# Cross attention on one core: fixed PSUM slots, a new order of the cycle, and one 129-column matmul for values high, ones and values low

## The chip, the cores and the metric

The kernel runs on one core of a Trainium2 chip. Its time is the device time of one execution in microseconds, and the median of several runs is given. "Matmul" stands for an instruction of TensorE, with its weight load as an instruction of its own.

## The reference, cut to what matters

A block of a perceiver: cross attention from 512 queries to 8192 keys, causal self attention over the 512 rows, and a layer of eight experts. The change is in the first part:

```python
q = layernorm(x) @ Wq                      # 512 x 1024, 16 heads of 64
k, v = ctx @ Wk, ctx @ Wv                  # ctx 8192 x 384
sim = einsum('bhid,bhjd->bhij', q, k) * 64 ** -0.5
out = einsum('bhij,bhjd->bhid', softmax(sim), v)
x = x + out @ Wo + bo
```

## The kernel before

Every float32 operand is split into two float16 halves, high and low, and a product is taken as high x high + high x low + low x high. Heads go in 8 pairs, keys in 32 blocks of 256, so there are 256 (pair, block) cycles, numbered c, with j = c modulo 32. Keys and values are projected from the context anew for each pair.

In one cycle TensorE (`cycle(c)` under `block.tensor`) does:

- `scores`, twice (L347 to L353): 128 keys x 512 queries for both heads, 8 matmuls of 512 columns on 64 rows each, two side by side. The last two subtract the row of maxima.
- `maxima`, twice (L337): a rough product of queries and keys, 35 blocks ahead, from which VectorE reduces the largest value of each query (`reduce_maxima`, L600). This gives the row of maxima of the next pair.
- `weigh`, twice (L377 to L381): probabilities times values, for two heads and four query blocks of 128, three matmuls each. `VT` holds for each head 129 columns: values high (64), a column of ones, values low (64). The matmuls are probabilities high x (values high, ones), 65 columns; probabilities high x values low, 64 columns, added onto the same 64 output columns; probabilities low x (values high, ones), 65 columns.
- `project_keys` (L314), 38 blocks ahead, 9 matmuls of 256 columns, and `project_values` (L326), one block ahead, 18 of 128.

ScalarE takes the exponentials (`exp`, L527), copies them to float16 (`probabilities_high`, L534) and the keys to their high half (`keys_high`, L498). GpSimd forms the low half of the probabilities (L294). VectorE forms the low keys (`keys_low`, L573), both halves of the values (`values`, L591 and L593), reduces the maxima, and at j = 1 divides the finished output of the pair before by its sums (`normalise`, L626 and L629). At j = 28 it takes the whole maximum of the next pair (L606, L611), and TensorE turns it into a row at j = 30 (`max_row`). At j = 12 and j = 20 ScalarE and VectorE split the projection weights of a coming pair (`weights_high`, L482, and `weights_low`, L559).

PSUM has three slots of two banks and `pv`, where the output adds up. The slots rotate: `role(i, c)` is slot (i - c) modulo 3. In cycle c, role 0 takes the first scores and later the second maxima, role 1 the second scores and later keys and values, role 2 the first maxima. Each engine runs its own list in written order, and waits on semaphores of the others. The exponentials go to a ring of three float32 buffers (`P32_RING`), so that each waits for GpSimd to be done with the one three before it; the float16 halves have rings of four.

For c below 0 `early_cycle` fills the key ring; from c = 218 no keys are left to project, and from c = 221 no maxima. These last cycles are called short.

Of the kernel before, what the change touches and what calls it, by code (L numbers as in the profile page):

```python
# [21 lines left out]
P = 128  # L22
D = 512
T = 512
# [93 lines left out]
def cross_attention(nc, a, keep):  # L118
# [20 lines left out]
    with ExitStack() as ctx:  # L139
# [20 lines left out]
        O_view = O[:, :, 0:QT * (DH + 1)].rearrange("p h (q n) -> p h q n", n=DH + 1)  # L160
# [26 lines left out]
        def role(i, c):  # L187

            return slot[(i - c) % S_SLOTS]
# [4 lines left out]
        def has_v(c):  # L194
            return 0 <= c + 1 < BLOCKS
# [24 lines left out]
        with nc.Block() as block:  # L220
# [77 lines left out]
            def _(pe):  # L298
# [67 lines left out]
                def weigh(k):  # L366
# [6 lines left out]
                    v = VT[:, k % (2 * V_RING)]  # L373
                    for h in range(2):
                        for q in range(QT):
                            cols = slice(h * T + q * P, h * T + (q + 1) * P)
                            nc.tensor.matmul(O_view[:, h, q, :], ph[:, k % P_RING, cols], v[:, h, 0:DH + 1],  # L377
                                             start=(kb == 0 and q == 0), stop=False, skip_group_check=True)
                            nc.tensor.matmul(O_view[:, h, q, 0:DH], ph[:, k % P_RING, cols], v[:, h, DH + 1:VW],  # L379
                                             start=False, stop=False, skip_group_check=True)  # L380
                            i = nc.tensor.matmul(O_view[:, h, q, :], PL[:, k % P_RING, cols], v[:, h, 0:DH + 1],  # L381
                                                 start=False, stop=(kb == 2 * NBLOCK - 1), skip_group_check=True)
                    i.then_inc(pv_done, 1)

                def early_cycle(c):

                    if has_m(c):
                        for n in range(2):
# [6 lines left out]
                            if c == -1 and n == 1:  # L395
                                pe.wait_ge(mr_set, 1)
                            maxima(unit, role(2 + n, c))
                    if has_r(c):
                        pe.wait_ge(m_red, 2 * (c + M_AHEAD) + 1)
                        max_row(0, role(2, c))  # L400
# [10 lines left out]
                    if has_v(c):  # L411
                        pe.wait_ge(m_red, 2 * (c + M_AHEAD))
                        project_values(c + 1, role(1, c)[:, 1])
# [12 lines left out]
                def cycle(c):  # L426
                    p, j = at_pair(c)
                    if has_s(c):
# [3 lines left out]
                        if has_m(c - 1):  # L432
                            pe.wait_ge(m_red, 2 * (c - 1 + M_AHEAD) + 1)
                        else:
                            pe.wait_ge(v_done, c)
                        if has_r(c - 1):
                            pe.wait_ge(mr_set, p + 2)
                        scores(c, 0, role(0, c))
                        if has_m(c - 1):
                            pe.wait_ge(m_red, 2 * (c - 1 + M_AHEAD) + 2)  # L440
                        else:
                            pe.wait_ge(exp_done, 2 * c - 1)
                        scores(c, 1, role(1, c))
                    if has_m(c):
                        pe.wait_ge(k_lo, min(c + K_AHEAD, BLOCKS))
                        pe.wait_ge(v_done, c + 1)
                        maxima(2 * (c + M_AHEAD), role(2, c))
                        pe.wait_ge(exp_done, 2 * c + 1)
                        maxima(2 * (c + M_AHEAD) + 1, role(0, c))
                    if c >= 2:  # L450
                        weigh(2 * c - 3)
                    if j != 1 and 1 <= c <= BLOCKS:
                        weigh(2 * c - 2)
                    if has_r(c):
                        if has_m(c):
                            pe.wait_ge(m_red, 2 * (c + M_AHEAD) + 1)
                        else:
                            pe.wait_ge(v_done, c + 1)
                        max_row(p + 1, role(2, c))
                    if has_k(c) or has_v(c):  # L460
                        pe.wait_ge(exp_done, 2 * c + 2)
                    if has_k(c):
                        project_keys(c + K_AHEAD, role(1, c)[:, 0])
                    if has_v(c):
                        project_values(c + 1, role(1, c)[:, 1])
                    if j == 1 and c <= BLOCKS:
                        weigh(2 * c - 2)
# [8 lines left out]
            def _(act):  # L476
# [59 lines left out]
                def cycle(c):  # L536
                    exp(2 * c, role(0, c))
                    exp(2 * c + 1, role(1, c))
                    probabilities_high(2 * c)
                    if has_k(c):  # L540
                        keys_high(c + K_AHEAD, role(1, c)[:, 0])
# [14 lines left out]
            def _(dve):  # L556
# [66 lines left out]
                def normalise(p):  # L623

                    dve.wait_ge(pv_done, 2 * NBLOCK * (p + 1))
                    nc.vector.reciprocal(rec[:], O_view[:, :, :, DH]).then_inc(o_rec, 1)  # L626
                    dve.wait_ge(o_rec, p + 1)
                    for h in range(2):
                        i = nc.vector.tensor_tensor(o_all[:, p, :, h * DH:(h + 1) * DH], O_view[:, h, :, 0:DH],  # L629
                                                    rec[:, h].unsqueeze(2).to_broadcast([P, QT, DH]), ALU.mult)  # L630
                    i.then_inc(o_norm, 1)

                def early_cycle(c):
                    g = c + K_AHEAD
                    if has_m(c):
                        for n in range(2):
                            reduce_maxima(2 * (c + M_AHEAD) + n, role(2 + n, c))
# [7 lines left out]
                    row_and_weights(c)  # L645

                def row_and_weights(c):
# [3 lines left out]
                    if has_r(c):  # L651
                        set_rows(p + 1, role(2, c))
# [750 lines left out]
```

## Time and profile before

| | |
|---|---|
| median of 3 runs | 2087.42 us (2082.76 to 2087.95) |
| the profiled execution | 2086.07 us, span 2084.3 us |
| TensorE busy in the span | 1938.7 us (93%), 26364 matmuls |
| VectorE, ScalarE, GpSimd busy | 1202.6, 1312.4, 1172.1 us |
| mean granted clock of TensorE | 0.973 of 2.4 GHz |

Times of the trace count from the first instruction of the span. Matmul records overlap, since a matmul is recorded until its last result is written; their starts show the true spacing. Each record of weight loads (PEld) has its own line.

### The profile page before, as it was taken

Reading aid. Unit: us, or ns where it says so; the run is one execution under the profiler, and the core shown is the slowest. Engines: PE = TensorE matmul, PEld = TensorE weight load, DVE = VectorE, ACT = ScalarE, POOL = GpSimd, SP = SyncE. Lnnn points to the kernel's source line nnn. Section 1 sums busy time; section 2 is a strip of 40 time slices with the busy share of each in tenths; the row PEclk is TensorE's granted clock in tenths of the full one; section 3 lists DMA queues with packets and bytes.
Section 4 is the critical chain, followed back from the end, with each engine's and each line's share of the span. In section 5 each row is a group of like instructions: output and inputs, shape, how many; then the busy total and the mean of one; then the engine's idle time right before and its main releaser. Section 6 shows DMA issues by size and latency. Waiting matters only on the chain. (4 is left out here: it accounts for less than half of the span.)

```text
span 2084.3 us, 59712 instructions
## 1 busy us (share of the span) xinstructions
PE 1938.7 (93%) x26364; PEld 1291.2 (62%) x26364; DVE 1202.6 (58%) x1758; ACT 1312.4 (63%) x1603; POOL 1172.1 (56%) x576
## 2 busy tenths in 40 slices
PE   6879999999999999999999999999999987768998
PEld 3446666766766676667666766776677753454444
DVE  5885656656655665566566666665531126576453
ACT  5647666666676666666667666666788825564442
POOL 4426667666676666666666766766789940120000
PEclk9999999999999999999999999999999999788999
DMA  6300000000000000000000000000003100004310
GB/s 213 106 5 2 6 6 2 2 6 6 3 2 6 6 2 6 6 2 3 6 6 2 2 6 2 2 2 2 2 23 103 39 2 18 4 2 142 121 60 21
DMA packets 32172, 49.83 MB, mean 24 GB/s; under 512 B 2728, under 2 KB 18216, under 8 KB 31920
## 3 DMA queue, kind: packets, MB, share of 16 engines
q1 hardware_dynamic: 31920, 46.06, 6.9%
q8 instruction: 208, 3.41, 0.7%
q14 instruction: 44, 0.36, 0.1%
HBM read 43.96 MB, written 1.05 MB: 22 GB/s over the span
## 5 line engine op out<-in xcount | busy, mean ns | idle before, releaser
L294 POOL TENSOR_TENSOR pl<-p,ph 128x1024 f16<-128x1024 f32 x512 | 1089.2, 2131 | 476.1 <-ACT ph L534 476.1
L600 DVE TENSOR_REDUCE cmx<-slot 128x2 f32<-128x1024 f32 x512 | 603.7, 1221 | 251.9 <-PE slot L337 251.9
L527 ACT ACTIVATE p<-slot 128x1024 f32<-128x1024 f32 x512 | 496.4, 1021 | 167.3 <-PE slot L353 167.3
L534 ACT ACTIVATE ph<-p 128x1024 f16<-128x1024 f32 x512 | 535.5, 1054 | 0.0
L377 PEld LDWEIGHTS pv<-vt,ph 128*128 128x128 f16 x4096 | 378.5, 97 | 71.3 <-issue 52.5
L377 PE MATMUL pv<-vt,ph 128*128 128x65 f16 x4096 | 413.6, 195 | 3.0 <-POOL pl L294 3.0
L379 PE MATMUL pv<-vt,ph 128*128 128x64 f16 x4096 | 412.0, 196 | 0.0
L381 PE MATMUL pv<-vt,pl 128*128 128x65 f16 x4096 | 410.6, 194 | 0.0
L381 PEld LDWEIGHTS pv<-vt,pl 128*128 128x128 f16 x4096 | 383.2, 100 | 0.0
L379 PEld LDWEIGHTS pv<-vt,ph 128*128 128x128 f16 x4096 | 382.6, 98 | 0.0
L326 PE MATMUL slot<-w_hl,store 128*128 128x128 f16 x4608 | 299.6, 219 | 0.3 <-ACT p L527 0.3
L326 PEld LDWEIGHTS slot<-w_hl,store 128*128 128x128 f16 x4608 | 276.9, 98 | 5.8 <-ACT p L527 0.5
L498 ACT ACTIVATE k_high<-slot 128x256 f16<-128x256 f32 x218 | 83.7, 384 | 297.9 <-PE slot L314 297.9
L314 PE MATMUL slot<-store,w_hl 128*128 128x256 f16 x1962 | 253.1, 275 | 1.0 <-ACT p L527 1.0
L337 PE MATMUL slot<-k_high,queries_then_o 64*128 64x512 f16 x1024 | 194.2, 384 | 57.3 <-DVE vt L593 31.5
L573 DVE SCALAR_TENSOR_TENSOR k_low<-slot,k_high 128x256 f16<-128x256 f32 x218 | 92.3, 423 | 202.7 <-ACT k_high L498 201.9
L347 PE MATMUL slot<-queries_then_o,k_high 64*128 64x512 f16 x1024 | 196.9, 381 | 0.4 <-DVE max_rows L619 0.4
L353 PE MATMUL slot<-max_rows,unit_rows 64*128 64x512 f16 x1024 | 194.2, 376 | 0.0
L349 PE MATMUL slot<-queries_then_o,k_low 64*128 64x512 f16 x1024 | 194.2, 376 | 0.0
L351 PE MATMUL slot<-queries_then_o,k_high 64*128 64x512 f16 x1024 | 194.2, 376 | 0.0
L591 DVE TENSOR_SCALAR vt<-slot 128x256 f16<-128x256 f32 x256 | 109.0, 426 | 147.1 <-PE slot L326 147.0
L314 PEld LDWEIGHTS slot<-store,w_hl 128*128 128x128 f16 x1962 | 178.5, 99 | 21.2 <-ACT p L527 1.6
(180 smaller groups left out, 1723.9 us busy)
## 6 DMA issues: line engine op xcount, KB each, us to landing
store<-in_ctxT SPq DMA_DIRECT2D x32, 384.0 KB, 3.8
store<-in_L_ffn_w_in SPq DMA_DIRECT2D x8, 1024.0 KB, 7.5
store<-in_L_ffn_w_out SPq DMA_DIRECT2D x8, 1024.0 KB, 5.5
store<-in_L_xattn_Wo SPq DMA_DIRECT2D x1, 2048.0 KB, 9.0
w_raw<-in_wk_pairs SPq DMA_DIRECT2D x8, 192.0 KB, 2.4
w_raw<-in_wv_pairs SPq DMA_DIRECT2D x8, 192.0 KB, 2.3
p<-in_x SPq DMA_DIRECT2D x1, 1024.0 KB, 5.5
k_high<-in_L_xattn_Wq SPq DMA_DIRECT2D x1, 1024.0 KB, 9.0
```

Source lines behind the costliest of these rows:

```text
L294: nc.gpsimd.tensor_tensor(PL[:, k % P_RING], p32[:, k % P32_RING], ph[:, k % P_RING], ALU.subtract).then_inc(pl_ready, 1)
L314: i = nc.tensor.matmul(W[:, 0:BLOCK], w_hl[:, p % 2, 0, w, k, :], C[:, b, z, k, :], start=(k == 0 and (w, z) == (0, 0)), stop=(k == CT - 1 ...
L326: i = nc.tensor.matmul(W[:, n * P:(n + 1) * P], C[:, b, z, k, n * P:(n + 1) * P], w_hl[:, p % 2, 1, w, k, :], start=(k == 0 and (z, w) == ...
L337: i = nc.tensor.matmul(W[:, h, :], Q[rows, p, 0, q * P:(q + 1) * P], KH[rows, k_cols(p * NBLOCK + 2 * g, 2 * BLOCK)], start=True, stop=True)
L347: nc.tensor.matmul(W[:, h, :], KH[rows, cols], Q[rows, p, 0, :], start=True, stop=False)
L349: nc.tensor.matmul(W[:, h, :], KL[rows, cols], Q[rows, p, 0, :], start=False, stop=False)
L377: nc.tensor.matmul(O_view[:, h, q, :], ph[:, k % P_RING, cols], v[:, h, 0:DH + 1], start=(kb == 0 and q == 0), stop=False, skip_group_chec ...
L379: nc.tensor.matmul(O_view[:, h, q, 0:DH], ph[:, k % P_RING, cols], v[:, h, DH + 1:VW], start=False, stop=False, skip_group_check=True)
L381: i = nc.tensor.matmul(O_view[:, h, q, :], PL[:, k % P_RING, cols], v[:, h, 0:DH + 1], start=False, stop=(kb == 2 * NBLOCK - 1), skip_grou ...
L527: nc.scalar.activation(p32[:, k % P32_RING], W[:].rearrange("p h n -> p (h n)"), ACT.Exp, scale=EXP_SCALE).then_inc(exp_done, 1)
L534: nc.scalar.activation(ph[:, k % P_RING], p32[:, k % P32_RING], ACT.Copy).then_inc(ph_ready, 1)
L600: nc.vector.tensor_reduce(cmx[:, p % 2, :, 2 * (b % 2) + unit % 2, b // 2], W[:], X_AXIS, ALU.max).then_inc(m_red, 1)
```

## The change

It has three parts.

1. The slots are fixed: `SA` takes the first scores and then keys and values, `SB` the second scores and the row of maxima, `MAX` both maxima. The early cycles take their slots in turn by the number of the maxima.
2. The order of a cycle on TensorE is now: first maxima, first scores, second scores, second maxima, keys, values, both weighings of the block before. The values are those of the cycle's own block, no longer of the next. `keys_high` on ScalarE stands ahead of both copies of the probabilities. VectorE takes low keys and values at the end of the cycle, behind both reductions, where they stood at the start of the next.
3. In `weigh`, for three of the four query blocks, probabilities high meet all 129 columns of `VT` in one matmul, so that the products with values low stand in 64 output columns of their own. The fourth query block is as before, since a bank of 512 has no room for more (3 x 129 + 65 = 452). `normalise` adds the two parts up: two copies, two additions and four multiplies in place of two multiplies.

```diff
-        O_view = O[:, :, 0:QT * (DH + 1)].rearrange("p h (q n) -> p h q n", n=DH + 1)
+        O_wide = O[:, :, 0:(QT - 1) * VW].rearrange("p h (q n) -> p h q n", n=VW)
+        O_sums = O[:, :, DH:DH + (QT - 1) * VW + 1:VW]
+        O_last = O[:, :, (QT - 1) * VW:(QT - 1) * VW + DH + 1]
...
                     for h in range(2):
-                        for q in range(QT):
+                        for q in range(QT - 1):
                             cols = slice(h * T + q * P, h * T + (q + 1) * P)
-                            nc.tensor.matmul(O_view[:, h, q, :], ph[:, k % P_RING, cols], v[:, h, 0:DH + 1], ...)
-                            nc.tensor.matmul(O_view[:, h, q, 0:DH], ph[:, k % P_RING, cols], v[:, h, DH + 1:VW], ...)
-                            i = nc.tensor.matmul(O_view[:, h, q, :], PL[:, k % P_RING, cols], v[:, h, 0:DH + 1], ...)
+                            nc.tensor.matmul(O_wide[:, h, q, :], high[:, cols], v[:, h, :], ...)
+                            nc.tensor.matmul(O_wide[:, h, q, 0:DH + 1], low[:, cols], v[:, h, 0:DH + 1], ...)
+                        cols = slice(h * T + (QT - 1) * P, (h + 1) * T)
+                        nc.tensor.matmul(O_last[:, h, :], high[:, cols], v[:, h, 0:DH + 1], ...)
+                        nc.tensor.matmul(O_last[:, h, 0:DH], high[:, cols], v[:, h, DH + 1:VW], ...)
+                        i = nc.tensor.matmul(O_last[:, h, :], low[:, cols], v[:, h, 0:DH + 1], ...)
...
@@ block.tensor @@
                 def cycle(c):
                     p, j = at_pair(c)
+                    unit = 2 * (c + M_AHEAD)
+                    if has_m(c):
+                        pe.wait_ge(k_hi, (unit // 4) * 2 + 2)
+                        pe.wait_ge(m_red, unit)
+                        maxima(unit, MAX)
                     if has_s(c):
...
+                        if has_k(c - 1):
+                            pe.wait_ge(k_lo, c + K_AHEAD)
+                        if c == 0:
+                            pe.wait_ge(m_red, unit)
+                        pe.wait_ge(v_done, c)
+                        scores(c, 0, SA)
                         if has_r(c - 1):
                             pe.wait_ge(mr_set, p + 2)
+                        pe.wait_ge(exp_done, 2 * c)
+                        scores(c, 1, SB)
                     if has_m(c):
+                        pe.wait_ge(m_red, unit + 1)
+                        maxima(unit + 1, MAX)
+                    if has_v(c):
                         pe.wait_ge(exp_done, 2 * c + 1)
+                        if has_k(c):
+                            project_keys(c + K_AHEAD, SA[:, 0])
+                        project_values(c, SA[:, 1])
+                    if has_r(c):
+                        pe.wait_ge(exp_done, 2 * c + 2)
+                        max_row(p + 1, SB)
+                    if 1 <= c <= BLOCKS:
                         weigh(2 * c - 2)
+                        weigh(2 * c - 1)
...
@@ block.scalar @@
                 def cycle(c):
-                    exp(2 * c, role(0, c))
-                    exp(2 * c + 1, role(1, c))
+                    exp(2 * c, SA)
+                    exp(2 * c + 1, SB)
+                    if has_k(c):
+                        keys_high(c + K_AHEAD, SA[:, 0])
                     probabilities_high(2 * c)
-                    if has_k(c):
-                        keys_high(c + K_AHEAD, role(1, c)[:, 0])
                     probabilities_high(2 * c + 1)
...
@@ block.vector @@
                 def normalise(p):
                     dve.wait_ge(pv_done, 2 * NBLOCK * (p + 1))
+                    nc.vector.reciprocal(rec[:], O_sums).then_inc(o_rec, 1)
                     for h in range(2):
+                        nc.vector.tensor_copy(o_sum[:, h], O_wide[:, h, :, DH + 1:VW]).then_inc(o_rec, 1)
+                    dve.wait_ge(o_rec, 5 * p + 3)
+                    for h in range(2):
+                        nc.vector.tensor_tensor(o_sum[:, h], O_wide[:, h, :, 0:DH], o_sum[:, h], ALU.add).then_inc(o_rec, 1)
+                    dve.wait_ge(o_rec, 5 * p + 5)
+                    for h in range(2):
+                        cols = slice(h * DH, (h + 1) * DH)
+                        nc.vector.tensor_tensor(o_all[:, p, 0:QT - 1, cols], o_sum[:, h],
+                                                rec[:, h, 0:QT - 1].unsqueeze(2).to_broadcast([P, QT - 1, DH]), ALU.mult)
+                        i = nc.vector.tensor_scalar(o_all[:, p, QT - 1, cols], O_last[:, h, 0:DH],
+                                                    rec[:, h, QT - 1:QT], None, ALU.mult)
...
                  def cycle(c):
-                    if c >= 1 and has_k(c - 1):
-                        keys_low(c - 1 + K_AHEAD, role(1, c - 1)[:, 0])
-                    if has_v(c - 1):
-                        values(c, role(1, c - 1)[:, 1])
                     if has_m(c):
-                        reduce_maxima(2 * (c + M_AHEAD), role(2, c))
+                        reduce_maxima(2 * (c + M_AHEAD), MAX)
                     if has_o(c):
                         normalise(p - 1)
                     if has_m(c):
-                        reduce_maxima(2 * (c + M_AHEAD) + 1, role(0, c))
-                    row_and_weights(c)
+                        reduce_maxima(2 * (c + M_AHEAD) + 1, MAX)
+                    if has_k(c):
+                        keys_low(c + K_AHEAD, SA[:, 0])
+                    if has_v(c):
+                        values(c, SA[:, 1])
+                    row_and_weights(c, SB)
```

## Rows read from the trace of the kernel before

**Rows 1.** Busy time by stage: bounds, length, each engine's busy us, clock, DMA.

```profile
156.15:1508.39 1352.24, 1312.32 (x20571) 929.54 (x20569) 831.61 (x1134) 915.03 (x1093) 920.37 (x433) 0.99 0.01 4
...
1523.57:1675.31 151.74, 150.96 (x2798) 108.65 (x2797) 32.33 (x74) 129.68 (x136) 143.00 (x69) 1.00 0.18 57
```

**Rows 2.** Timeline of one main cycle: start, duration, engine, line, tile, count.

```profile
1002.60 0.39 PE L347 MATMUL slot<-queries_then_o,k_high 64*128 64x512 f16 x2
...
1003.67 1.94 ACT L527 ACTIVATE p<-slot 128x1024 f32<-128x1024 f32 x2 [0.65 <-PE slot L353]
...
1004.33 0.81 PE L337 MATMUL slot<-k_high,queries_then_o 64*128 64x512 f16 x4
1004.75 0.10 PEld L337 LDWEIGHTS slot<-k_high,queries_then_o 64*128 64x128 f16 x2 [0.53 <-ACT p L527]
1004.75 2.36 DVE L600 TENSOR_REDUCE cmx<-slot 128x2 f32<-128x1024 f32 x2 [1.17 <-PE slot L337]
...
1005.08 0.20 PE L377 MATMUL pv<-vt,ph 128*128 128x65 f16 x1
...
1006.56 1.14 PE L314 MATMUL slot<-store,w_hl 128*128 128x256 f16 x9
...
1007.54 1.17 PE L326 MATMUL slot<-w_hl,store 128*128 128x128 f16 x18
1007.74 0.38 ACT L498 ACTIVATE k_high<-slot 128x256 f16<-128x256 f32 x1 [1.18 <-PE slot L314]
1008.02 1.05 ACT L534 ACTIVATE ph<-p 128x1024 f16<-128x1024 f32 x1
1008.15 0.42 DVE L573 SCALAR_TENSOR_TENSOR k_low<-slot,k_high 128x256 f16<-128x256 f32 x1 [1.04 <-ACT k_high L498]
...
1008.64 0.39 PE L347 MATMUL slot<-queries_then_o,k_high 64*128 64x512 f16 x2
...
1008.74 0.43 DVE L591 TENSOR_SCALAR vt<-slot 128x256 f16<-128x256 f32 x1 [0.16 <-PE slot L326]
...
1009.14 2.13 POOL L294 TENSOR_TENSOR pl<-p,ph 128x1024 f16<-128x1024 f32 x1 [0.37 <-ACT ph L534]
```

**Rows 3.** View of waits, 800 to 1200: total us, times, longest.

```profile
PEld slot L337 <- ACT p L527: 32.0, 60, 0.5
```

**Rows 4.** Timeline of the main loop's first cycle.

```profile
146.16 1.94 ACT L527 ACTIVATE p<-slot 128x1024 f32<-128x1024 f32 x2 [0.48 <-PE slot L353]
...
148.16 1.16 PE L314 MATMUL slot<-store,w_hl 128*128 128x256 f16 x9 [0.52 <-ACT p L527]
```

**Rows 5.** Timeline of a cycle with a weight split.

```profile
623.37 0.51 ACT L482 ACTIVATE w_hl<-w_raw 128x384 f16<-128x384 f32 x1
...
623.92 2.17 DVE L559 SCALAR_TENSOR_TENSOR w_hl<-w_raw,w_hl 128x384 f16<-128x384 f32 x1 [2.40 <-ACT w_hl L482]
...
627.36 0.61 PE L337 MATMUL slot<-k_high,queries_then_o 64*128 64x512 f16 x4 [2.42 <-DVE vt L593]
```

**Rows 6.** TensorE over the 13 split cycles, one window each: length, busy, clock.

```profile
222.60:231.10 8.50, 6.08 (x99) 1.00 0.10 25
273.40:283.10 9.70, 7.28 (x96) 0.82 0.07 22
```

**Rows 7.** Instruction groups by form, 800 to 1200: busy us, mean ns.

```profile
L600 DVE TENSOR_REDUCE cmx<-slot 128x2 f32<-128x1024 f32 x127 | 149.9, 1221 | 72.7 <-PE slot L337 72.7
...
L611 DVE TENSOR_SCALAR m<-cm 128x8 f16<-128x8 f32 x2 | 2.7, 1326 | 0.1
...
L629 DVE TENSOR_TENSOR queries_then_o<-pv,rec 128x256 f32<-128x256 f32 x4 | 1.5, 419 | 0.1
```

**Rows 8.** Timeline of a short cycle near the loop's end.

```profile
1666.49 0.39 PE L347 MATMUL slot<-queries_then_o,k_high 64*128 64x512 f16 x2
...
1669.80 1.17 PE L326 MATMUL slot<-w_hl,store 128*128 128x128 f16 x18
...
1670.90 0.39 PE L347 MATMUL slot<-queries_then_o,k_high 64*128 64x512 f16 x2
```

More of the change, by code:

```diff
@@ L185, in cross_attention, with early_slot @@
         Q_AFTER = {1: 0, 3: 1, 6: 2, 9: 3, 12: 4, 15: 5, 18: 6, 21: 7}
-        def role(i, c):
-            return slot[(i - c) % S_SLOTS]
+        SA, SB, MAX = slot
+        def early_slot(unit):
+            return slot[unit % S_SLOTS]
         def has_k(c):
@@ L194, in has_v @@
         def has_v(c):
-            return 0 <= c + 1 < BLOCKS
+            return 0 <= c < BLOCKS
         def has_m(c):
@@ L373, in weigh @@
                     v = VT[:, k % (2 * V_RING)]
+                    high, low = ph[:, k % P_RING], PL[:, k % P_RING]
                     for h in range(2):
-                        for q in range(QT):
+                        for q in range(QT - 1):
                             cols = slice(h * T + q * P, h * T + (q + 1) * P)
-                            nc.tensor.matmul(O_view[:, h, q, :], ph[:, k % P_RING, cols], v[:, h, 0:DH + 1],
+                            nc.tensor.matmul(O_wide[:, h, q, :], high[:, cols], v[:, h, :],
                                              start=(kb == 0 and q == 0), stop=False, skip_group_check=True)
[L379 to L382, printed above, removed]
+                            nc.tensor.matmul(O_wide[:, h, q, 0:DH + 1], low[:, cols], v[:, h, 0:DH + 1],
+                                             start=False, stop=(kb == 2 * NBLOCK - 1), skip_group_check=True)
+                        cols = slice(h * T + (QT - 1) * P, (h + 1) * T)
+                        nc.tensor.matmul(O_last[:, h, :], high[:, cols], v[:, h, 0:DH + 1],
+                                         start=False, stop=False, skip_group_check=True)
+                        nc.tensor.matmul(O_last[:, h, 0:DH], high[:, cols], v[:, h, DH + 1:VW],
+                                         start=False, stop=False, skip_group_check=True)
+                        i = nc.tensor.matmul(O_last[:, h, :], low[:, cols], v[:, h, 0:DH + 1],
+                                             start=False, stop=(kb == 2 * NBLOCK - 1), skip_group_check=True)
                     i.then_inc(pv_done, 1)
@@ L394, in early_cycle @@
                                 pe.wait_ge(m_red, unit - 2)
-                            if c == -1 and n == 1:
+                            if has_r(c - 1):
                                 pe.wait_ge(mr_set, 1)
-                            maxima(unit, role(2 + n, c))
+                            maxima(unit, early_slot(unit))
                     if has_r(c):
-                        pe.wait_ge(m_red, 2 * (c + M_AHEAD) + 1)
-                        max_row(0, role(2, c))
+                        pe.wait_ge(m_red, 2 * (c + M_AHEAD))
+                        max_row(0, early_slot(2 * (c + M_AHEAD) + 2))
                     g = c + K_AHEAD
```

47 lines of the change are left out of this document (5 added, 42 removed).

## The prediction

> **What bounds the kernel now.** I read the busy time by stage first, to find the stage that the change touches. From the first scores of block 2 to those of block 218 the main loop takes 1352.24 us, and after the last key block a short form of it takes 151.74 us [rows 1]. The rest is work that the edit does not touch, or some 20 us around the ends of the loop. TensorE is busy nearly all of both stages, but its records overlap, so I read the timeline for the real spacing.
>
> One cycle of the main loop runs from the matmul at 1002.60 to the same one at 1008.64, 6.04 us [rows 2]. TensorE goes through it as follows. Two sets of scores, eight pairs of 512 columns, take 1.73 (1002.60 to 1004.33), so 0.216 a pair. Then come a maxima pair (0.216), a wait that ends at 1004.75, and the second pair. The 48 weighing matmuls start at 1005.08, 0.11 after the pair's 0.216 is over. They take 1.48, the keys 0.98, and the 18 value matmuls and the step to the next scores 1.10. I call such a step between matmuls on 64 rows and on 128 rows a turn. Two things are left for a new order: the wait (1004.55 to 1004.75, 0.20) and the turns (about 0.10 each). The view of waits names what ends the first: the maxima wait for the exponential that reads their slot, 60 times in 400 us [rows 3]. The other engines have gaps of their own, so TensorE's order and its waits set the cycle.
>
> **Columns or loads.** The nine key matmuls cost 109 ns each for 256 columns at 2.4 GHz (106.7 ns), so 2.3 ns come on top of the columns [rows 2]. By that, 65, 64 and 65 columns should cost 29.4 + 29.0 + 29.4 = 87.8 ns. The measured triple is 1.48/16 = 92.3 ns. The surplus of 4.5 ns looks like weight loads that cannot quite keep up with so few columns; with 129 columns in front they have time. I price the new pair at 56.1 + 29.4 = 85.5 ns, a gain of 6.8 ns. Bounds: nothing gained (0), or only the one gap saved (2.3). There are 12 such pairs per cycle, so the weighing goes from 1.48 to 1.40 us (bounds 1.48 and 1.40). The columns, 1552 for each weighing, stay the same; 12 of 48 instructions go. The row of before is nearer to columns than to instructions: 18 matmuls of 128 columns take 1.10 with a turn, 56 ns each, about twice the short ones.
>
> The Trainium skill (TensorE: Matmul & The Clock Gate, LDWEIGHTS) gives a load's time as its columns divided by 1.2, which is 107 ns for 128; by that alone 12 loads fewer would be worth over a microsecond a cycle. Its loads here start 31 ns apart, so the trace doesn't agree with that as a spacing.
>
> **The new cycle.** I put the new order on the old durations, from the start (0) of the first maxima. Maxima 0.22, scores A to 1.08, scores B to 1.95, maxima 2 to 2.16. The keys wait for the exponential of slot A. It is done 2.15 after the scores began (1002.60 to the load at 1004.75 that waited for it [rows 2]), so at 2.37: a wait of 0.21, in which the turn is hidden. That a key matmul behind such a wait needs no turn on top is shown at the loop's start: it began at 148.16, 0.06 after the exponentials' record ended at 148.10 [rows 4]. Keys end at 3.35, values at 4.35 (1.10 less the turn), weighing at 5.75, turn to 5.85. That is 0.19 less than 6.04: the wait and one turn were 0.20 + 0.11 and are 0.21 now, so 0.10 there, and 0.08 in the weighing (rounding makes up the rest). If the turn came on top after all, the cycle would be 5.95.
>
> Does anything end later than these? VectorE: a reduction starts 0.42 after its maxima pair (1004.33 to 1004.75) and lasts 1.2, so maxima 1 is reduced at 1.64, before maxima 2 asks for the slot at 1.95. The second runs from 2.36 to 3.58. Keys high starts 0.20 behind the keys, at 3.55, keys low 0.41 later, 3.96 to 4.39. The values start 0.20 behind their matmuls, at 4.55, and end 0.88 later, 5.43 (two instructions of 0.43 and a step). The next scores A, at 5.85 + 0.22 = 6.07, wait for both: some 0.5 to spare. ScalarE: the exponentials start 1.07 after scores A, at 1.29 and 2.2. Keys high now stands before the first copy of the probabilities, which so begins at 3.83 (0.28 behind, [rows 2]). GpSimd starts 1.12 behind that (1008.02 to 1009.14), at 4.95, and ends at 7.1; the next cycle's second exponential, which needs that buffer, begins at 5.85 + 2.2 = 8.05. Some 0.9 to spare. Those covers hide the move of keys low and values to the end of VectorE's cycle. The removed look-ahead of the values costs nothing while they hold.
>
> 216 cycles x (-0.19) = **-41.0**, and three cycles without keys -0.6.
>
> **Weight splits.** 216 x 6.045 = 1305.7, so the stage holds 46.5 us more than its plain cycles. 13 cycles have a VectorE split of new projection weights. One such [rows 5]: ScalarE's part at 623.37, VectorE's 2.17 from 623.92, then keys low and values, and TensorE stands idle for 2.42 until 627.36. Of the 13, five cost 2.4 us over a plain cycle. Eight show a granted clock of 0.82 or 0.83 over the whole cycle, where the others have 1.00 [rows 6], and cost 3.9; TensorE idled before its clock fell to 1.2 GHz. Together 5 x 2.4 + 8 x 3.9 = 43. Now the split follows the values at the cycle's end. ScalarE reaches its part at 5.74 (behind two copies of 1.05 that overlap by 0.1), VectorE's runs from 6.29 (0.55 later) and ends at 8.46; the next overlaps it by 0.08. The reduction of maxima 1 so ends at 9.60, and maxima 2, ready at 5.85 + 1.95 = 7.80, starts at 9.73: 1.9 idle, 1.8 of it lost. 13 x 1.8 = 24. How often the clock falls behind a shorter idle no row shows; between 0 and 13 times 1.5 I take 5, that is 7.5. Sum 31.5: **-11.5** (bounds -19 and +1).
>
> The Trainium skill (TensorE: Matmul & The Clock Gate, HAM oscillation) has it that waits for data drop the array to half rate; the eight rows at 0.82 or 0.83 agree with it.
>
> **What it adds.** (a) Normalising: 1.0 us before (two multiplies of 0.42 and a reciprocal). Interpolating between 256 elements in 0.42 [rows 7] and 1024 in 1.22 [rows 7], 192 take 0.35. Six such, two of 64 and the reciprocal, overlapped and with their waits, come to 2.6. It stands between the two reductions, so the second ends at 5.45, keys low at 5.85 and values at 6.75: scores A start 0.8 late. It used to be covered by a weighing put off to the cycle's end. Six times, with maxima around it: +4.5. In the short cycles it ends before the values. After the last weighing nothing covers it: +1.6. (b) The whole maximum has an instruction of 1.33 [rows 7]; with the short reduction ahead of it I take 1.6. It now falls behind the values, so the next reduction of maxima 1 ends at 8.2 and maxima 2 starts 0.55 late: 6 x 0.55 = +3. (c) The row of maxima costs its eight matmuls on either side: 0. (d) Late start of the loop: the first values are no longer projected ahead, but one weighing more is done early: 0. Together **+9.1**.
>
> **Short cycles.** Without maxima and keys TensorE had no wait: from the scores at 1666.49 over the weighing and the values at 1669.80 to the next scores at 1670.90 [rows 8] a cycle is 4.41, and it is busy for 150.96 of the stage's 151.74 us [rows 1]. Now the values stand straight behind the scores and wait for exponential A, at 2.15; values end at 3.15, weighing at 4.55, turn to 4.66: 0.25 more. 34 x 0.25 = +8.5. The stage holds 151.74 - 34 x 4.41 = 1.8 us of extras, of which about 1.2 go. **+7.3**. GpSimd, 4.26 for two differences of 2.13 [rows 2], stays below 4.66.
>
> Sum: -41.0 - 0.6 - 11.5 + 9.1 + 7.3 = -36.7. The profiled execution took 2086.07 us, of which 2084.3 is span; so **2049.4**. Its own time is 1.35 below the median of the three runs (2087.42) and inside their spread. I predict 2049.5.
>
> **Rivals.**
> 1. The forecast: wait moved to the keys, one turn hidden, 6.8 ns per pair. 58 in 100, range 2041 to 2060.
> 2. The 129-column matmul gains nothing, the pair costs 92 ns like the triple: 251 cycles x 0.08 = +20, 2070. For it: no row has 129 columns. Against: key and value rows follow the columns. 14 in 100.
> 3. The turn follows the wait: 218 x 0.10 = +22, 2071. Against: [rows 4]. 5 in 100.
> 4. The clock: if all 13 splits drop it, +12, 2061; if none does, 2042. 8 in 100.
> 5. Both 2 and 3: the cycle stays at 6.03, and 2049.4 + 42 = 2091; the change does not do what it says. 4 in 100.
> 6. Each load and matmul costs the same, whatever the columns: 12 x 30.8 ns = 0.37 a cycle in place of 0.08, 251 x 0.29 = 73 less, 1976. Against: 56 and 109 ns for 128 and 256 columns. 4 in 100. The Trainium skill's load time, above, would speak for it.
> 7. Slower: a new ring through GpSimd. Keys high, keys low, values and the next scores A now stand in line behind exponential B, and that waits for GpSimd's difference of the cycle before. It has 0.9 to spare there, and the values 0.5 behind it. Were the ring 1.6 longer (0.9 and 0.5 to use up the covers, 0.19 to lose the gain), it would decide. At 6.15 a cycle: 216 x 0.105 = 23, plus 9.1 + 7.3 - 11.5 = 5, so 2114. 7 in 100.
>
> Faster by over 0.3% (about what a measurement of this kernel tells from no change): 1, 2, 3, 4 and 6, 0.89; within 0.3%: 0.03, from case 5; slower: 0.08, from 7 and the rest of 5. Range 2036 to 2072: it holds 1 to 4, about 85 in 100; its upper end is the bound of one unknown cost, its lower end a clock that never falls and a cycle 0.03 shorter.
>
> **What the profile after would show.** A main cycle of 5.85; keys that wait 0.2 for the exponential; 36 weighing matmuls in 1.40; 13 idle times of 1.9; short cycles of 4.66 with values waiting 0.3; cycles with a normalisation 0.8 longer. The prediction fails if the first scores wait for values or keys low in plain cycles, if 36 matmuls take 1.48, or if the second exponential waits for GpSimd.

## The result and the profile after

| | before | after |
|---|---|---|
| median | 2085.66 us (4 runs, 2082.76 to 2087.95) | 2033.82 us (4 runs, 2032.85 to 2038.52) |
| profiled execution | 2086.07 us, span 2084.3 | 2034.62 us, span 2032.8 |
| mean granted clock | 0.973 | 0.982 |

The ratio is 0.9761, with a 95% interval of 0.9749 to 0.9773. The kernel became faster, as forecast, but by 51.8 us where 36.7 were worked out, and 2033.8 lies below the range (2036 to 2072). Something in the sum is missing. The tables of busy time, by engine and by stage, for the kernel after; the stages are the same two as in [rows 1], 216 main cycles and 34 short ones:

```profile
PE 1895.7 (93%) x23292; PEld 1284.3 (63%) x23292; DVE 1225.6 (60%) x1806; ACT 1313.0 (65%) x1603; POOL 1167.3 (57%) x576
```

```profile
155.51:1446.25 1290.74, 1269.57 (x17978) 921.48 (x17976) 849.82 (x1171) 916.08 (x1093) 915.50 (x433) 1.00 0.01 4
...
1460.74:1622.20 161.46, 151.45 (x2392) 108.40 (x2390) 35.91 (x80) 130.17 (x137) 143.71 (x69) 1.00 0.17 53
```

The main stage lost 61.5 us (1352.24 before), the short one gained 9.7 (151.74). I set this against the prediction's terms. A main cycle on the timeline of the kernel after, the counterpart of [rows 2]:

```profile
1016.05 0.39 PE L342 MATMUL slot<-k_high,queries_then_o 64*128 64x512 f16 x2
...
1016.28 0.38 PE L352 MATMUL slot<-queries_then_o,k_high 64*128 64x512 f16 x2
...
1017.35 1.94 ACT L528 ACTIVATE p<-slot 128x1024 f32<-128x1024 f32 x2 [1.25 <-PE slot L358]
...
1018.01 0.38 PE L342 MATMUL slot<-k_high,queries_then_o 64*128 64x512 f16 x2
1018.43 1.16 PE L319 MATMUL slot<-store,w_hl 128*128 128x256 f16 x9
...
1019.42 1.17 PE L331 MATMUL slot<-w_hl,store 128*128 128x128 f16 x18
1019.62 0.38 ACT L499 ACTIVATE k_high<-slot 128x256 f16<-128x256 f32 x1 [0.33 <-PE slot L319]
1019.90 1.99 ACT L535 ACTIVATE ph<-p 128x1024 f16<-128x1024 f32 x2
1020.04 0.43 DVE L574 SCALAR_TENSOR_TENSOR k_low<-slot,k_high 128x256 f16<-128x256 f32 x1 [0.38 <-ACT k_high L499]
1020.62 0.43 DVE L592 TENSOR_SCALAR vt<-slot 128x256 f16<-128x256 f32 x1 [0.16 <-PE slot L331]
1021.03 2.13 POOL L299 TENSOR_TENSOR pl<-p,ph 128x1024 f16<-128x1024 f32 x1 [1.59 <-ACT ph L535]
1021.09 0.42 DVE L594 SCALAR_TENSOR_TENSOR vt<-slot,vt 128x256 f16<-128x256 f32 x1
1021.94 0.39 PE L342 MATMUL slot<-k_high,queries_then_o 64*128 64x512 f16 x2
```

From 1016.05 to 1021.94 it is 5.89 us. The second maxima pair starts at 1018.01 and has streamed by 1018.22; the keys wait until 1018.43, as forecast, for the exponential. VectorE's and ScalarE's instructions stand where the prediction put them, within 0.1. So the plain cycle is understood, and is even 0.04 longer than predicted. The surprise is in the 13 cycles with a weight split. One of them, in the kernel after (the counterpart of [rows 5]):

```profile
219.13 4.54 POOL L299 TENSOR_TENSOR pl<-p,ph 128x1024 f16<-128x1024 f32 x2 [1.67 <-ACT ph L535]
...
219.90 0.51 ACT L483 ACTIVATE w_hl<-w_raw 128x384 f16<-128x384 f32 x1
...
220.44 1.24 DVE L560 SCALAR_TENSOR_TENSOR w_hl<-w_raw,w_hl 128x384 f16<-128x384 f32 x1 [0.83 <-ACT w_hl L483]
...
221.60 1.21 DVE L601 TENSOR_REDUCE cmx<-slot 128x2 f32<-128x1024 f32 x1
...
222.87 0.39 PE L342 MATMUL slot<-k_high,queries_then_o 64*128 64x512 f16 x2 [0.72 <-DVE cmx L601]
```

VectorE's part, the same instruction on the same 128 x 384 elements, lasts 1.24 us, not 2.17. In all 13 such cycles:

```profile
L560 DVE SCALAR_TENSOR_TENSOR w_hl<-w_raw,w_hl x16: 544/1235/1235, 3.7 to 1369.1; 128x384 f16<-128x384 f32 x16
```

(1235 ns is the median; the shortest are those of the fill, where GpSimd had nothing to do.) TensorE idles for 0.88 (from 221.99, where the scores have streamed, to 222.87), each cycle costs 0.78 over a plain one, and the granted clock, the column before the last two, stays at 1.00 over all 13 (the first and the last; [rows 6] has the same view before):

```profile
220.04:226.70 6.66, 5.94 (x86) 4.24 (x83) 4.87 (x6) 4.58 (x6) 4.53 (x3) 1.00 0.12 32
...
1368.70:1375.40 6.70, 5.99 (x88) 4.27 (x87) 4.87 (x6) 4.60 (x6) 4.57 (x3) 1.00 0.00 0
```

The GpSimd row beside VectorE's instruction tells more. In the kernel after, GpSimd's first difference began at 219.13 and took 2.13, so it ended at 221.26, and VectorE's part ended at 221.68, 0.41 later. Before, in the cycle of [rows 5], GpSimd did this:

```profile
623.55 2.13 POOL L294 TENSOR_TENSOR pl<-p,ph 128x1024 f16<-128x1024 f32 x1 [0.38 <-ACT ph L534]
```

It ended at 625.68, and VectorE's part (623.92 + 2.17 = 626.09) again 0.41 later. That is the theory to test: a VectorE instruction with two inputs in SBUF waits for GpSimd's running instruction, and its recorded duration holds the wait.

### The profile page after: what moved, and what is told of

Read it like the earlier page. It is cut to its first block and busy times, and to the rows that moved or that the text cites. A ratio compares the mean times of both kernels' runs of the same rounds, so it can differ in the third digit from the quotient of the medians.

```text
span 2032.8 us, 53835 instructions
## 1 busy us (share of the span) xinstructions
PE 1895.7 (93%) x23292; PEld 1284.3 (63%) x23292; DVE 1225.6 (60%) x1806; ACT 1313.0 (65%) x1603; POOL 1167.3 (57%) x576
## 5 line engine op out<-in xcount | busy, mean ns | idle before, releaser
L601 DVE TENSOR_REDUCE cmx<-slot 128x2 f32<-128x1024 f32 x512 | 623.7, 1224 | 316.9 <-PE slot L342 316.9
L535 ACT ACTIVATE ph<-p 128x1024 f16<-128x1024 f32 x512 | 510.9, 1050 | 0.0
L383 PE MATMUL pv<-vt,ph 128*128 128x129 f16 x3072 | 373.7, 220 | 3.9 <-POOL pl L299 2.7
L385 PE MATMUL pv<-vt,pl 128*128 128x65 f16 x3072 | 366.9, 193 | 0.0
L383 PEld LDWEIGHTS pv<-vt,ph 128*128 128x128 f16 x3072 | 280.5, 97 | 5.1 <-POOL pl L299 4.3
L385 PEld LDWEIGHTS pv<-vt,pl 128*128 128x128 f16 x3072 | 278.4, 98 | 0.0
L319 PEld LDWEIGHTS slot<-store,w_hl 128*128 128x128 f16 x1962 | 174.2, 98 | 127.8 <-ACT p L528 106.1
L388 PE MATMUL pv<-vt,ph 128*128 128x65 f16 x1024 | 199.5, 195 | 0.0
L390 PE MATMUL pv<-vt,ph 128*128 128x64 f16 x1024 | 199.1, 194 | 0.0
L392 PE MATMUL pv<-vt,pl 128*128 128x65 f16 x1024 | 196.7, 192 | 0.0
L574 DVE SCALAR_TENSOR_TENSOR k_low<-slot,k_high 128x256 f16<-128x256 f32 x218 | 92.5, 424 | 79.1 <-ACT k_high L499 79.1
```

The lines of the kernel that those rows point to most:

```text
L319: i = nc.tensor.matmul(W[:, 0:BLOCK], w_hl[:, p % 2, 0, w, k, :], C[:, b, z, k, :], start=(k == 0 and (w, z) == (0, 0)), stop=(k == CT - 1 ...
L383: nc.tensor.matmul(O_wide[:, h, q, :], high[:, cols], v[:, h, :], start=(kb == 0 and q == 0), stop=False, skip_group_check=True)
L385: nc.tensor.matmul(O_wide[:, h, q, 0:DH + 1], low[:, cols], v[:, h, 0:DH + 1], start=False, stop=(kb == 2 * NBLOCK - 1), skip_group_check= ...
L388: nc.tensor.matmul(O_last[:, h, :], high[:, cols], v[:, h, 0:DH + 1], start=False, stop=False, skip_group_check=True)
L390: nc.tensor.matmul(O_last[:, h, 0:DH], high[:, cols], v[:, h, DH + 1:VW], start=False, stop=False, skip_group_check=True)
L392: i = nc.tensor.matmul(O_last[:, h, :], low[:, cols], v[:, h, 0:DH + 1], start=False, stop=(kb == 2 * NBLOCK - 1), skip_group_check=True)
```

## The experiments

Theory A is the one above. The rivals: B, the missing gain comes from the wide matmul; C, the split has a duration of its own and the new order hides more of it. Ratios are to the kernel before, run on the same chip between them.

**1 and 2. The two halves of the change, each alone.** The first puts the wide weighing and its normalisation into the kernel before. The second puts the weighing and normalisation of before into the kernel after.

The first, on the kernel before, cut; the rest of it is `weigh` and `normalise` as in the kernel after:

```diff
-        O_view = O[:, :, 0:QT * (DH + 1)].rearrange("p h (q n) -> p h q n", n=DH + 1)
+        O_wide = O[:, :, 0:(QT - 1) * VW].rearrange("p h (q n) -> p h q n", n=VW)
...
```

> The kernel before with the 129-column weighing and the longer normalisation alone; slots and order as before. Theory A (the matmul is worth what its columns and loads cost, about 0.06 us a cycle by the trace of after): 251 x 0.06 = 15 less, the six covered normalisations now push the second reduction and cost about 1 us each, the last one 1.6 more: about 2078 against 2086, the plain cycle 5.98 against 6.04, and the 13 weight splits still idle TensorE for 2.4 us. Rival B (the extra gain of the change comes from the wide matmul, fewer loads being worth 0.12 or more a cycle): 2055 or less.

> The kernel after with the weighing and the normalisation of before. Theory A (order and slots carry the change, and with them the shorter weight splits): plain cycle 5.95, short cycle 4.75, splits idle TensorE 0.8 to 0.9, about 2045. Rival B (wide matmul): 2065 or more.

Measured: wide alone 2113.46 us, ratio 1.0127 (1.0094 to 1.016), slower, by 0.9 to 1.6%. Order alone 2038.13, ratio 0.9781 (0.9765 to 0.9798). B is out: the order carries the change. In the first kernel the plain cycle is 5.995 in place of 6.043, so the wide matmul gains 0.048 a cycle. Its 13 splits still cost 42.9 us in sum (43.1 before). But the cycle that normalises takes 10.3 us and the one behind it 7.7. The granted clock is 0.76 and 0.87 over these two; TensorE is busy for 6.69 of the first one's 10.30:

```profile
557.20:567.50 10.30, 6.69 (x77) 4.78 (x77) 8.75 (x14) 3.34 (x6) 4.98 (x3) 0.76 0.01 2
567.50:575.20 7.70, 7.70 (x93) 4.71 (x89) 3.63 (x5) 5.19 (x6) 3.59 (x2) 0.87 0.00 0
```

VectorE and GpSimd in the first of them:

```profile
558.63 0.21 DVE L635 RECIPROCAL rec<-pv 128x8 f32<-128x8 f32 x1
558.75 0.57 DVE L637 COPY o_sum<-pv 128x192 f32<-128x192 f32 x2
559.26 4.33 POOL L297 TENSOR_TENSOR pl<-p,ph 128x1024 f16<-128x1024 f32 x2 [1.41 <-ACT ph L543]
559.36 0.62 DVE L640 TENSOR_TENSOR o_sum<-pv,o_sum 128x192 f32<-128x192 f32 x2
560.01 1.60 DVE L644 TENSOR_TENSOR queries_then_o<-o_sum,rec 128x192 f32<-128x192 f32 x1
561.54 0.27 DVE L646 TENSOR_SCALAR queries_then_o<-pv,rec 128x64 f32<-128x64 f32 x1
561.73 2.07 DVE L644 TENSOR_TENSOR queries_then_o<-o_sum,rec 128x192 f32<-128x192 f32 x1
...
563.92 1.21 DVE L609 TENSOR_REDUCE cmx<-slot 128x2 f32<-128x1024 f32 x1
```

The two multiplies of `o_sum` by `rec`, both in SBUF, last 1.60 and 2.07 us for 192 elements; the additions, of which one input is in PSUM, take 0.62 for two, though GpSimd is at work all the while. Each multiply ends 0.22 after one of GpSimd's instructions does. I had expected 1 us for this; the miss is the same one as in the prediction. In the second kernel the main cycle is 5.938, and its 13 splits cost 0.71 to 0.72 each: the shorter split came with the order, not with the matmul.

**3. GpSimd's instruction cut short in the kernel before.** In the 13 cycles with a split the second difference is taken over 64 of 1024 columns; part of the low halves is left out.

```diff
+                    p, j = at_pair(k // 2)
+                    n = 64 if k % 2 and (j == 20 and p + 2 < PAIRS or j == 12 and p + 1 < PAIRS) else 2 * T
-                    nc.gpsimd.tensor_tensor(PL[:, k % P_RING], p32[:, k % P32_RING], ph[:, k % P_RING],
+                    nc.gpsimd.tensor_tensor(PL[:, k % P_RING, 0:n], p32[:, k % P32_RING, 0:n], ph[:, k % P_RING, 0:n],
```

> The kernel before, with 13 of the 512 differences on GpSimd (the second of each cycle with a weight split) taken over 64 of 1024 columns only, which leaves out part of the low halves of the probabilities. Theory A (VectorE's split, with two inputs in SBUF, is held until GpSimd's running instruction ends, so that 2.17 us are 1.76 of waiting and 0.41 of work): the split lasts 0.55, each such cycle costs about 0.8 over a plain one in place of 2.4 or 3.9, the clock no longer falls behind them, 33 us less, about 2053. Rival C (the split simply takes 2.17, and the new order hides more of it): nothing changes, 2086.

Measured: 2052.75 us, ratio 0.9847 (0.9831 to 0.9863), where A said 2053. VectorE was not touched, and its instruction went from 2.17 to 0.56:

```profile
224.40 0.31 POOL L296 TENSOR_TENSOR pl<-p,ph 128x64 f16<-128x64 f32 x1 [0.38 <-ACT ph L536]
...
224.77 0.56 DVE L561 SCALAR_TENSOR_TENSOR w_hl<-w_raw,w_hl 128x384 f16<-128x384 f32 x1 [2.40 <-ACT w_hl L484]
```

Each split now costs 0.77 over a plain cycle in place of 2.4 or 3.9, and no cycle of the main loop behind one has a lower clock. The whole main stage is 33.1 us shorter (1352.24 to 1319.16) with every plain cycle at 6.043 as before.

**4. ScalarE's part of the split earlier, in the kernel after.** Theory A makes a forecast here that looks odd: the instruction gets longer and nothing changes.

```diff
                     exp(2 * c + 1, SB)
+                    weights_high(c)
                     if has_k(c):
                         keys_high(c + K_AHEAD, SA[:, 0])
                     probabilities_high(2 * c)
                     probabilities_high(2 * c + 1)
-                    weights_high(c)
```

> The kernel after, with ScalarE's part of the weight split ahead of the keys' high half, some 2.4 us earlier; VectorE's part stays where it is, at the end of its cycle. Theory A (held by GpSimd): VectorE starts it about 0.85 earlier, it lasts 2.05 in place of 1.235 and ends at the same moment as before, with GpSimd's instruction plus 0.41, so TensorE's idle time and the total stay as in the kernel after, about 2034. Rival C (it has a duration of its own, and the wait for ScalarE's part decides): it starts 0.85 earlier and ends 0.85 earlier, the 0.78 that each of the 13 cycles costs is gone, about 2024.

Measured: 2035.86 us, ratio 0.9761 (0.9745 to 0.9778), the ratio of the kernel after. The split's VectorE part:

```profile
221.05 4.54 POOL L299 TENSOR_TENSOR pl<-p,ph 128x1024 f16<-128x1024 f32 x2 [1.67 <-ACT ph L535]
221.46 2.15 DVE L560 SCALAR_TENSOR_TENSOR w_hl<-w_raw,w_hl 128x384 f16<-128x384 f32 x1
```

It lasts 2.15 now, and each of the 13 cycles still costs 0.78. A duration of its own (C) would have made each cheaper by that much.

**5. The split in GpSimd's gap, in the kernel after.** ScalarE's part as in the fourth, and VectorE's ahead of the keys' low half.

```diff
                     if has_m(c):
                         reduce_maxima(2 * (c + M_AHEAD) + 1, MAX)
+                    weights_low(c)
                     if has_k(c):
                         keys_low(c + K_AHEAD, SA[:, 0])
```

> The kernel after, with both parts of the weight split moved: ScalarE's between the exponentials and the keys' high half, VectorE's between the second reduction and the keys' low half. There the trace of after has GpSimd idle for about 1.5 us. Theory A (held by GpSimd only): VectorE's part lasts 0.55 in place of 1.235, TensorE doesn't wait for it, the 13 cycles cost 0 to 0.1 over a plain one in place of 0.78, 10 us less, about 2024. Rival C (a duration of 1.2 or more of its own): it pushes keys low and values by more than their 0.5 to spare, and about 0.7 a cycle stays: 2033.

Measured: 2022.34 us, ratio 0.9707 (0.969 to 0.9723). The instruction stands between two of GpSimd's, and takes 0.56:

```profile
213.30 4.21 POOL L299 TENSOR_TENSOR pl<-p,ph 128x1024 f16<-128x1024 f32 x2 [1.67 <-ACT ph L535]
...
217.33 0.52 ACT L483 ACTIVATE w_hl<-w_raw 128x384 f16<-128x384 f32 x1
...
217.89 0.56 DVE L560 SCALAR_TENSOR_TENSOR w_hl<-w_raw,w_hl 128x384 f16<-128x384 f32 x1
...
219.19 4.21 POOL L299 TENSOR_TENSOR pl<-p,ph 128x1024 f16<-128x1024 f32 x2 [1.67 <-ACT ph L535]
```

The 13 cycles cost 0.06 us over plain ones, in sum.

**6. The short cycles: weighing first, values in the free slot.** With `short(c)` for a cycle with scores but no maxima (cut):

```diff
+                    if short(c) and j != 1:
+                        weigh(2 * c - 2)
+                        weigh(2 * c - 1)
+                    if short(c):
...
+                        project_values(c, MAX[:, 1])
...
```

> The kernel after, with the 35 short cycles in the order scores, weighing, values, the values in the slot that the maxima no longer use. If the wait of the values for the first exponential is what made them longer, they take 4.35 (the 4.41 of before less the 0.05 of the wide weighing) in place of 4.69: 33 x 0.33 = 11 less, about 2023. If something else did (GpSimd, which needs 4.26 for two differences and their gaps), 4.5 to 4.69.

Measured: 2048.2 us, ratio 0.9831 (0.9815 to 0.9848), slower than the kernel after. The short cycle is 5.07, outside both forecasts, and the reason stands in the middle of the weighing:

```profile
1501.55 2.14 POOL L302 TENSOR_TENSOR pl<-p,ph 128x1024 f16<-128x1024 f32 x1
...
1503.02 0.19 PE L395 MATMUL pv<-vt,pl 128*128 128x65 f16 x1
...
1503.74 0.23 PE L386 MATMUL pv<-vt,ph 128*128 128x129 f16 x1 [0.54 <-POOL pl L302]
```

I had moved both weighings of a block ahead of the values; the second now asks for GpSimd's second difference before it is ready. In the kernel before it ran a cycle later.

**7. Wide weighing alone, with another normalisation.** As the first, but no instruction with two tensors in SBUF: the low part (PSUM) times `rec`, then per query block high part (PSUM) times a scalar plus that. Against the first experiment's kernel, cut:

```diff
...
-                        nc.vector.tensor_tensor(o_all[:, p, 0:QT - 1, cols], o_sum[:, h], rec[...]..., ALU.mult)
+                        for q in range(QT - 1):
+                            nc.vector.scalar_tensor_tensor(out=o_all[:, p, q, cols], in0=O_wide[:, h, q, 0:DH],
+                                                           scalar=rec[:, h, q:q + 1], in1=o_sum[:, h, q], op0=ALU.mult,
+                                                           op1=ALU.add)
```

> The first experiment (order and slots of before, wide weighing) with a normalisation whose instructions have at most one tensor in SBUF each: the low part times the reciprocals, then the high part times a reciprocal plus that. Theory A (its two multiplies with both inputs in SBUF were held behind GpSimd, which made the normalisation 5.4 us long and the wide matmul alone slower than nothing): it lasts 2.5 to 3, the cycle of the normalisation costs 1.5 to 2.5 over a plain one in place of 4.3, the one behind it nothing in place of 1.7, about 2085. Rival D (it is the number of instructions, not the hold): it stays at 2105 or more.

Measured: 2080.31 us, ratio 0.9992 (0.9973 to 1.001), where the first had 1.0127: some 30 us less. The normalisation has two more instructions and takes 2.5 us in place of 5.4, with GpSimd at work beside it:

```profile
351.27 0.21 DVE L635 RECIPROCAL rec<-pv 128x8 f32<-128x8 f32 x1
351.52 0.62 DVE L638 TENSOR_TENSOR o_sum<-pv,rec 128x192 f32<-128x192 f32 x2
351.91 4.22 POOL L297 TENSOR_TENSOR pl<-p,ph 128x1024 f16<-128x1024 f32 x2 [1.40 <-ACT ph L543]
352.17 0.67 DVE L645 SCALAR_TENSOR_TENSOR queries_then_o<-pv,rec,o_sum 128x64 f32<-128x64 f32 x3
...
352.95 0.66 DVE L645 SCALAR_TENSOR_TENSOR queries_then_o<-pv,rec,o_sum 128x64 f32<-128x64 f32 x3
...
353.72 1.22 DVE L609 TENSOR_REDUCE cmx<-slot 128x2 f32<-128x1024 f32 x1
```

Its cycle costs 0.9 over a plain one in place of 4.3. So D is out. By the starts of the scores, 250 shorter cycles gain 11.7 us and the seven normalisations inside the loop cost 6.7; over the whole kernel the ten runs (2074.94 to 2093.68) don't tell it from the kernel before.

**8. Several moves together, on the kernel after.** Fifth, sixth and seventh, and the whole maximum in the same gap. (What the expectation calls the third is the seventh here.)

> The two experiments before on the kernel after together, with the normalisation of the third and the whole maximum taken in the same gap of GpSimd as the weight split. Theory A: 10 less for the splits, 11 for the short cycles, 2 for the whole maximum, 1 to 3 for the normalisations: 2008 to 2011. If the moves stand in each other's way, 2015 or more.

Measured: 2032.94 us, ratio 0.975 (0.9733 to 0.9766). The fault of the sixth came along (short cycles 5.07); the splits cost nothing, and the whole maximum and the normalisation save 3 us over the main stage.

**9. One head of a weighing ahead of the keys**, on the fifth.

```diff
+                        if has_m(c) and c >= 1 and j != 1:
+                            weigh(2 * c - 2, (0,))
                         pe.wait_ge(exp_done, 2 * c + 1)
                         if has_k(c):
                             project_keys(c + K_AHEAD, SA[:, 0])
...
-                        weigh(2 * c - 2)
+                        weigh(2 * c - 2, (1,) if has_m(c) and j != 1 else (0, 1))
```

> The kernel of the split in the gap (2022), with one head of the first weighing (18 matmuls fewer behind, 9 of 36 moved) ahead of the keys, where TensorE waits for the first exponential. If that wait of 0.205 is real idle time and nothing else comes due, it is filled, the turn of 0.10 shows again, and the cycle is 5.78 in place of 5.887: 205 x 0.10 = 21 less, about 2001. If the values, 0.25 later, hold up the next scores (0.5 to spare by the prediction), 2010 or more.

Measured: 2003.79 us, ratio 0.9614 (0.9598 to 0.963). The cycle is 5.777: the wait before the keys is gone and the turn of 0.10 is back. The other cycles cost 5.6 us more than in the fifth; the one behind the whole maximum, for one, takes 6.62 in place of 6.27.

**10 and 11. The lag given back, and everything together.** In the short cycles `weigh(2 * c - 3)` and `weigh(2 * c - 2)` ahead of the values in the free slot; the tenth with the moves of the eighth, the eleventh with that of the ninth besides.

```diff
+                    if short(c):
+                        if short(c - 1):
+                            weigh(2 * c - 3)
+                        if j != 1:
+                            weigh(2 * c - 2)
...
+                        project_values(c, MAX[:, 1])
...
```

> The kernel of the split in the gap, the new normalisation and the whole maximum in the gap, and the short cycles once more: weighing ahead of the values in the free slot, but with the second weighing of a block one cycle later, as in the kernel before. In the first try both weighings stood behind GpSimd's second difference (36 matmuls in 2.1 us with a gap inside, cycle 5.07). If that lag is what it lacked, the short cycle is 4.36, 11 less than 4.69, and the whole about 2008; if not, 5.07 again and 2033.

> The two experiments before in one kernel. If their gains add up (21 and 13 from 2022): about 1988.

Measured: 2012.74 us, ratio 0.9651 (0.9635 to 0.9667), and 1988.02 us, ratio 0.9545 (0.9529 to 0.9561), the fastest kernel of this study. The short cycle is 4.37 in both, so the values' wait for the first exponential is what had made it longer. The tenth lies 5 us above its forecast: from the scores of block 2 to those of block 255 it is 13.2 shorter than the fifth, as expected, but what stands behind took 413.6 us in place of 407.8, at a granted clock of 0.90 in place of 0.92; nearly all of that is work that the edit does not touch. The eleventh met its sum though neither part had met its own (18.5 and 9.6 by the medians, where 21 and 13 were set down), so that the number came out is in part luck. The two stages of the eleventh:

```profile
156.30:1411.03 1254.73, 1253.24 (x17978) 932.82 (x17976) 835.22 (x1183) 916.03 (x1093) 910.35 (x433) 1.00 0.01 4
...
1425.38:1576.43 151.05, 148.59 (x2370) 106.01 (x2371) 31.73 (x79) 129.89 (x137) 143.20 (x69) 1.00 0.18 57
```

## Why the prediction was wrong, step by step

Changes in us, after less before, taken from the starts of the first scores of blocks 2, 218, 221 and 255:

| term | predicted | measured |
|---|---|---|
| 216 plain cycles | -41.0 | -33.7 (6.043 to 5.887) |
| 13 weight splits | -11.5 | -32.9 (43.1 to 10.2) |
| covered normalisations | +4.5 | +2.8 (0.47 each) |
| whole maximum | +3 | +2.3 (0.39 each) |
| three cycles without keys | -0.6 | -0.7 |
| short cycles | +7.3 | +9.7 |
| last normalisation | +1.6 | +0.8 |
| fill, and all behind the loop | 0 | +0.2 |
| sum | -36.7 | -51.5 |

**The step that failed** is "VectorE's 2.17 from 623.92", and with it "VectorE's runs from 6.29 (0.55 later) and ends at 8.46". The start was right to the hundredth (220.44, in a cycle that began at 214.15), the duration was not. I took the recorded duration as the instruction's own. It was 1.76 of waiting for GpSimd and 0.41 until its end (0.55 when nothing holds it), and where it stands against GpSimd's instructions decides how long it seems. In the new order it starts when GpSimd has 0.82 to go. The instruction got 0.94 shorter, and the loss per split 0.78 in place of 1.8. The clock did the rest: I let it fall behind 5 of 13 splits (7.5 us), and it fell behind none. Before, it fell behind 8 of 13 idle times of 2.4; behind idle times of 0.9 and less it did not fall in the main loop of the kernel after, nor in the third experiment. (13 x 1.8 is 23.4 and not the 24 of the prediction, which matters little here.) A warning stood in the trace of before, and I did not heed it: the shortest of this instruction is 0.55, in the fill, where GpSimd is idle, and the median four times that.

```profile
L559 DVE SCALAR_TENSOR_TENSOR w_hl<-w_raw,w_hl x16: 549/2174/2174, 4.0 to 1426.8; 128x384 f16<-128x384 f32 x16
```

The Trainium skill says this too (SBUF — State Buffer, Who interferes with whom): "A DVE instruction with two SBUF inputs contends with a GpSimd instruction that reads SBUF", and the one that issues second waits for the whole of the other. The trace agrees: 1.76 or 0.82 of waiting, then 0.41. GpSimd's differences read SBUF and write it; which of the two holds VectorE no run here tells apart.

**The plain cycle** had the right mechanism, and its term was 7.3 too large. The wait before the keys is 0.205 and hides the turn, and nothing else came late. The weighing takes 1.42, not 1.40 (36 starts from 1020.425 to 1021.812, read to the nanosecond, and 0.03), and my running sum in hundredths lost 0.02: from the maxima at 1.95 to the next cycle's it is 3.93, and I had 3.90. So the pair of 129 and 65 columns gains some 4 to 5 ns, not 6.8. (Two more slips of the prediction, both small: 1.48/16 is 92.5 ns, not 92.3, and 6 x 0.55 for the whole maximum is 3.3, not 3.) The two experiments with each half agree: 0.048 a cycle on the old order, 0.051 on the new (5.938 less 5.887).

**What it adds.** The normalisation took 2.6 us in the covered cycles, as worked out, and cost 0.47, not 0.8: the values ended 6.44 after the first maxima, not at 6.75, and by the prediction's own steps (6.75 less 6.07) the delay was 0.68. But in the one that falls into the short cycles, which I had costed at nothing, a multiply with both inputs in SBUF lasted 2.30 us, and ended 0.22 after GpSimd's first difference:

```profile
1479.48 4.22 POOL L299 TENSOR_TENSOR pl<-p,ph 128x1024 f16<-128x1024 f32 x2 [0.47 <-ACT ph L535]
...
1481.62 2.30 DVE L636 TENSOR_TENSOR queries_then_o<-o_sum,rec 128x192 f32<-128x192 f32 x1
```

That cycle took 6.11 in place of 4.69, which is most of what the short stage has over its forecast. The short cycle itself is 4.69, where 4.66 was forecast, and the values wait for the first exponential as said.

**The rivals.** The turn on top (3), the costs per instruction (6) and the ring through GpSimd (7) did not happen. A wide matmul worth nothing (2, and 5 with it) is out by its 0.05 a cycle. The clock that never falls (4) did happen, for its 7.5 us. None of the signs named as the prediction's failing showed up, as all of them were of plain cycles. Nothing in the list could make the idle time of a split shorter: the duration itself was never doubted. The same cause, missed, made me expect 2078 of the wide matmul alone, which took 2113.

## What to carry to other kernels

A VectorE duration read from a profile need not be the work of the instruction: compare its minimum and median, and if they differ, see what GpSimd was doing at its start and end. In a kernel like this one, an instruction with two inputs in SBUF belongs into GpSimd's gaps, or is better written with one input in PSUM. And when a new order is costed from old durations, every instruction whose duration depends on its neighbours must be costed anew.

## What was not expected of the hardware

- The hold is visible on both sides. In the kernel after, the GpSimd instruction behind the split lasted longer: 4.54 for two (219.13) in place of 4.21 in other cycles (1479.48 has 4.22).
- An instruction of eight elements, the scaling of the whole maximum ([rows 7]: 1.33 us), takes 1.45 in the kernel after (first row) and 0.17 in the tenth experiment's kernel (second row), where it stands in the gap:

```profile
L612 DVE TENSOR_SCALAR m<-cm x8: 171/1448/1711, 134.1 to 1460.5; 128x8 f16<-128x8 f32 x8
...
L633 DVE TENSOR_SCALAR m<-cm x8: 171/172/173, 133.1 to 1445.7; 128x8 f16<-128x8 f32 x8
```

  It has one input, in SBUF. In both kernels the seven long ones end 25 or 26 ns after a GpSimd instruction does, having started 1.30 (before), 1.42 and once 1.69 us (after) ahead of that end. So GpSimd holds it too. The Trainium skill names `tensor_scalar` among the operations that can enter a two-port mode and so contend with GpSimd (SBUF — State Buffer, Who interferes with whom); the trace agrees as far as the hold goes, and does not show the mode.
- Removing one in four loads and matmuls at equal columns gained 0.05 us in 1.48. Weight loads of 128 columns started 31 ns apart in the kernel before; as an estimate from the prediction's 92.3 ns a triple, less 87.8 for its columns, they held up matmuls of 64 and 65 columns by about 1.5 ns each.
